# A table of places for the steps of five engines in a four-block graph network

**Trace summary.** How to read it: one execution, slowest core, us unless ns; L and a number is a source line. 1 busy time by engine, 2 the same in 40 slices (tenths; PEclk the granted TensorE clock), 3 DMA queues, 4 the chain that set the end, 5 groups by cost and what they waited for, 6 DMA issues and landing times.

```text
span 2264.3 us, 38206 instructions
## 1 busy us (share of the span) xinstructions
PE 1795.1 (79%) x13328; PEld 1510.5 (67%) x13328; DVE 1678.4 (74%) x4347; ACT 1283.9 (57%) x3089; POOL 481.1 (21%) x539
## 2 busy tenths in 40 slices
PE   2668887887878888887887888788787887888775
PEld 2556766776666767766776676677666676676664
DVE  4358777787878778787777868777787877868674
ACT  1237465574746557475565746556475565746563
POOL 0212130222214022221402213022221302213010
PEclk8789899898989989998898888988988998999997
DMA  3031231304123140312204123130312204122030
GB/s 116 0 107 38 80 75 50 86 20 117 39 71 74 37 110 20 116 39 70 66 20 117 38 80 75 51 86 20 114 41 70 66 20 117 38 89 67 20 85 10
DMA packets 73310, 144.58 MB, mean 64 GB/s; under 512 B 10528, under 2 KB 29728, under 8 KB 73120
## 3 DMA queue, kind: packets, MB, share of 16 engines
q1 hardware_dynamic: 73120, 142.13, 23.5%
HBM read 66.59 MB, written 8.39 MB: 33 GB/s over the span
## 4 chain that ended last, share of the span: by engine, by line
PE 45%; DVE 21%; issue 13%; ACT 13%; POOL 5%; DMA 1%; SPq 1%; DVEq 0%; POOLq 0%; ACTq 0%
PE front L513 12%; PE turned L653 5%; PE front L502 3%; DVE probsT_lo L940 3%; PE front L503 3%; PE front L504 3%; PE mixed L668 3%; DVE masked L934 3%; ACT probsT_hi L1082 3%; ACT masked L1075 2%; PE front L552 2%; ACT fT_hi L1021 2%; DVE norm_r_stats L747 2%; POOL x L1203 2%; PE front L495 2%
## 5 line engine op out<-in xcount | busy, mean ns | idle before, releaser
L940 DVE SCALAR_TENSOR_TENSOR probsT_lo<-turned,probsT_hi 128x512 f16<-128x512 f32 x512 | 352.4, 688 | 99.4 <-ACT probsT_hi L1082 90.3
L653 PE MATMUL turned<-ident,masked 128*128 128x128 f32 x2048 | 354.6, 300 | 54.7 <-ACT masked L1075 54.6
L1075 ACT ACTIVATE masked<-masked,minus_top 128x512 f32<-128x512 f32 x512 | 370.2, 723 | 16.6
L934 DVE CUSTOM_DVE_ANT_0 masked<-back,adj_b 128x512 f32<-128x512 f32 x512 | 348.4, 681 | 31.9 <-PE back L646 27.1
L646 PE MATMUL back<-k_stack,q_stack 128*128 128x512 f32 x512 | 253.2, 500 | 126.6 <-DVE top L934 117.8
L1082 ACT ACTIVATE probsT_hi<-turned 128x512 f16<-128x512 f32 x512 | 296.4, 579 | 58.0 <-PE turned L653 57.9
L653 PEld LDWEIGHTS turned<-ident,masked 128*128 128x128 f32 x2048 | 237.9, 152 | 79.3 <-ACT masked L1075 72.7
L668 PE MATMUL mixed<-v_parts,probsT_hi 128*128 128x96 bf16 x2048 | 256.9, 217 | 27.7 <-DVE probsT_lo L940 22.2
L668 PEld LDWEIGHTS mixed<-v_parts,probsT_hi 128*128 128x128 f16 x2048 | 180.4, 102 | 138.9 <-issue 69.1
L1073 ACT ACTIVATE minus_top<-top 128x1 f32<-128x1 f32 x512 | 102.5, 200 | 294.0 <-DVE top L934 291.4
L668 PE MATMUL mixed<-v_parts,probsT_lo 128*128 128x96 bf16 x2048 | 252.3, 215 | 0.0
(11 more groups left out here) (179 smaller groups left out, 4656.0 us busy)
## 6 DMA issues: line engine op xcount, KB each, us to landing
adjT_f<-in_adjT SPq DMA_DIRECT2D x16, 1024.0 KB, 6.4
adj_f<-in_adj SPq DMA_DIRECT2D x16, 1024.0 KB, 8.6
adj_b<-in_adj SPq DMA_DIRECT2D x16, 1024.0 KB, 11.3
q_stack<-bT_hi SPq DMA_DIRECT2D x128, 128.0 KB, 2.4
q_stack<-bT_lo SPq DMA_DIRECT2D x128, 128.0 KB, 2.4
k_stack<-g_hi SPq DMA_DIRECT2D x128, 128.0 KB, 2.4
k_stack<-g_lo SPq DMA_DIRECT2D x128, 128.0 KB, 2.4
x<-in_x SPq DMA_DIRECT2D x16, 512.0 KB, 3.9
```

Source lines behind the costliest of these rows:

```text
L653: last = nc.tensor.transpose(turned.tile(t)[:, cols(k)], masked[:, t % SLOTS, cols(k)], ident[:])
L934: back.drain(nv.tensor_tensor_reduce(out=masked[:, t % SLOTS], in0=back.tile(u)[:], in1=adj_b[:, t % 4], scale=1.0, scalar=-3e38, op0=ALU. ...
L940: turned.drain(nv.scalar_tensor_tensor(probsT_lo[:, t % 2], turned.tile(t)[:], PROB_SCALE, probsT_hi[:, t % 2], ALU.mult, ALU.subtract), t)
L1075: act(masked[:, t % SLOTS], masked[:, t % SLOTS], ACT.Exp, bias=minus_top[:, t:t + 1], accum_out=prob_sum[:, t:t + 1]).then_inc(exp_done.s ...
```

**Old kernel.**

| | before |
|---|---|
| median of 3 runs | 2262.13 us (2258.29 to 2266.9) |
| profiled execution | 2266.11 us, span 2264.3 us |
| TensorE matmul (PE) busy | 1795.1 us, 79% |
| TensorE weight load (PEld) busy | 1510.5 us, 67% |
| VectorE (DVE) busy | 1678.4 us, 74% |
| ScalarE (ACT) busy | 1283.9 us, 57% |
| GpSimd (POOL) busy | 481.1 us, 21% |
| granted TensorE clock, mean | 0.894 |
| chain that ended last | PE 45%, DVE 21%, issue 13%, ACT 13%, POOL 5% |

**Computes.**

```python
def reference(x, adj, ...):                # x (16, 512, 256), adj (16, 512, 512), about 2% nonzero
    h = relu(layernorm(x))                 # block 0: weighted mean over neighbours
    agg = einsum('bij,bjf->bif', adj, h) / maximum(sum(adj, -1), 1e-6)
    x = x + relu(concat([h, agg]) @ W.T)
    h = relu(layernorm(x))                 # block 1: two hypergraph convolutions, H = (adj != 0)
    r = relu(Dn * (H @ (Be * (H.T @ (h @ W1.T)))) + b1)
    y = Dn * (H @ (Be * (H.T @ (layer_norm(r, gamma, beta) @ W2.T)))) + b2
    x = x + y + h
    h = relu(layernorm(x))                 # block 2: attention, 8 heads of 32
    scores = einsum('bhqd,bhkd->bhqk', q, k) * SCALE * (adj + adj)
    ctx = einsum('bhqk,bhkd->bhqd', softmax(scores), v)
    x = x + ctx @ Wo.T + bo
    h = relu(layernorm(x))                 # block 3: graph convolution with the normalised mask
    return x + tanh(norm(adj) @ (h @ W) + b)
```

**Change tried.** The lists FRONT, HEAD, TAIL, PACE and FRONT_SLOT and the function that merged them are replaced by one table, WHEN. For each engine it names each step (a stage and its number) and its place, counted from a zero in the attention of the same batch. The length of the period is the number of steps of the engine (144 on TensorE, 134 on VectorE), and the steps of all batches are sorted by batch times period plus place. Every step of the tables, the attention tiles too, so has a place of its own. SyncE's loads are split into four steps, which with the stacks and the store are sorted in the same way; the load of adjT waits for the drained front banks in its own right, and the first load of adj_b for the weights. The bodies of the steps on the other engines are the same. The diff, with FRONT, HEAD, TAIL and FRONT_SLOT left out:

```diff
+WHEN = {
+    "tensor": {
+        "turn0": [-167, -166],
+        "project0": [-153, -152, -150, -148],
+        "aggregate0": [-144, -139, -128, -127],
+        "edges1": [-108, -102],
+        "nodes1": [-94, -90],
+        "expand1": [-81, -79, -72, -68],
+        "turn1": [-64, -63, -56, -55],
+        "contract1": [-49, -48, -45, -44],
+        "edges2": [-37, -34],
+        "nodes2": [-29, -28],
+        "turn2": [-21, -20],
+        "queries": [-17, -16],
+        "keys": [-13, -12],
+        "values": [-11, -10],
+        "scores": [-7, -5, -3, -2, 1, 3, 6, 10, 14, 18, 23, 25, 26, 31, 33, 41, 43, 44, 48, 51, 58, 59, 64, 68, 69,
+            73, 84, 85, 87, 91, 102, 103],
+        "probs": [-1, 2, 4, 7, 11, 13, 20, 22, 27, 29, 32, 35, 37, 40, 45, 49, 53, 55, 60, 62, 66, 70, 75, 78, 82,
+            86, 92, 94, 97, 105, 106, 109],
+        "context": [8, 9, 12, 15, 19, 21, 24, 28, 30, 34, 38, 39, 46, 47, 52, 56, 57, 61, 67, 71, 74, 77, 79, 83,
+            90, 93, 98, 101, 104, 108, 111, 112],
+        "turn_ctx": [113, 114],
+        "output2": [117, 118],
+        "turn3": [119, 120],
+        "project3": [125, 126],
+        "aggregate3": [129, 130],
+    },
+    "vector": {
+        "norm0": [-160],
+        "masks": [-158, -157, -151, -145],
+        "turn0": [-152, -148],
+        "edge_masks": [-133, -122, -116, -105],
+        "aggregate0": [-129, -120, -115, -113],
+        "update0": [-125, -117, -114, -110],
+        "norm1": [-108],
+        "edges1": [-90, -88],
+        "nodes1": [-81, -79],
+        "expand1": [-73, -70, -65, -62],
+        "norm_r": [-59],
+        "turn1": [-57, -56, -52, -51],
+        "contract1": [None, -43, None, -42],
+        "edges2": [-36, -34],
+        "nodes2": [-31, -30],
+        "norm2": [-25],
+        "turn2": [-20, -19],
+        "queries": [-13, -12],
+        "keys": [-8, -7],
+        "keep": [-6],
+        "values": [-5, -4],
+        "value_parts": [-3, -1],
+        "scores": [-2, 0, 2, 3, 6, 8, 10, 15, 16, 25, 27, 33, 34, 37, 40, 42, 45, 48, 49, 54, 57, 58, 62, 65, 66,
+            71, 76, 80, 84, 85, 90, 93],
+        "probs": [4, 7, 11, 13, 22, 23, 28, 30, 32, 35, 38, 39, 41, 43, 47, 50, 52, 56, 59, 63, 67, 68, 73, 74, 79,
+            81, 86, 88, 89, 94, 96, 97],
+        "weigh": [31, 36, 51, 60, 70, 87, 95, 99],
+        "turn_ctx": [101, 102],
+        "output2": [105, 106],
+        "norm3": [107],
+        "turn3": [112, 113],
+        "project3": [118, 119],
+        "aggregate3": [124, 125],
+    },
+    "scalar": {
+        "apply0": [-129, -128],
+        "turn0": [-124, -121],
+        "project0": [-111, -110, -108, -107],
+        "apply1": [-88, -86],
+        "split1": [-85, -83],
+        "edges1": [-77, -72],
+        "nodes1": [-66, -64],
+        "expand1": [-51, -50, -49, -47],
+        "turn1": [-46, -45, -40, -39],
+        "contract1": [None, -32, None, -31],
+        "edges2": [-26, -24],
+        "norm2": [-18],
+        "turn2": [-14, -13],
+        "queries": [-9, -8],
+        "keys": [-5, -4],
+        "keep": [-3],
+        "scores": [0, 4, 5, 7, 8, 11, 12, 15, 16, 19, 20, 27, 28, 31, 35, 36, 40, 41, 44, 47, 49, 51, 53, 55, 56,
+            65, 67, 71, 74, 76, 79, 81],
+        "probs": [3, 6, 9, 10, 13, 14, 17, 18, 22, 25, 29, 30, 33, 34, 38, 39, 42, 46, 48, 50, 52, 54, 57, 61, 66,
+            68, 72, 73, 75, 80, 82, 84],
+        "turn_ctx": [86, 87],
+        "norm3": [88],
+        "turn3": [92, 93],
+        "project3": [98, 99],
+        "aggregate3": [102, 103],
+    },
+    "gpsimd": {
+        "norm0": [-26],
+        "norm1": [-18],
+        "split1": [-17, -16],
+        "edges1": [None, -15],
+        "norm_r": [-14],
+        "norm2": [-11],
+        "keep": [-8],
+        "value_parts": [-7, -5],
+        "base2": [-6],
+        "norm3": [1],
+        "aggregate3": [4, 5],
+    },
+    "sync": {
+        "load_adj": [-27],
+        "load_x": [-24],
+        "load_adjT": [-23],
+        "load_adj_b": [-16],
+        "stack": [-13, -12, -10, -8],
+        "store": [-2],
+    },
+}
+
+
+def in_order(engine, batches):
+
+    steps = [(stage, n, when) for stage, times in WHEN[engine].items() for n, when in enumerate(times)
+             if when is not None]
+    period = len(steps)
+    return [(stage, b, n) for _, stage, b, n in sorted(
+        (b * period + when, stage, b, n) for stage, n, when in steps for b in range(batches))]
+
+
...
-PACE = {
-    "tensor": [("scores", 1), ("context", -3), ("probs", -1)],
-    "vector": [("scores", 0), ("probs", -2), ("weigh", -3)],
-    "scalar": [("scores", 0), ("probs", -1)],
-    "gpsimd": [],
-}
-BEFORE, AFTER = 1, 3
...
-    step = []
-    for stage, ahead in pace:
-        u = t + ahead
-        if 0 <= u < NT and stage != "weigh":
-            step.append(("back", stage, u))
-        if 0 <= u < NT and stage == "weigh" and u % 4 == 3:
-            step.append(("back", stage, u // 4))
-    return step
-
-
-def body(engine, groups):
-
-
-
-    slots = ([[s] for s in HEAD]
-             + [attention_step(t, PACE[engine]) for t in range(-BEFORE, NT + AFTER)]
-             + [[s] for s in TAIL])
-    slots[len(HEAD) + BEFORE].append(("back", "value_parts", 1))
-    order, done = [], 0
-    for i, slot in enumerate(slots):
-        order += slot
-        while done < len(FRONT) and (FRONT_SLOT[engine][done] <= i or i == len(slots) - 1):
-            order.append(("front", *FRONT[done]))
-            done += 1
-    return [s for s in order if s[0] in groups]
-
-
-
...
         def program(eng, engine, steps):
 
-
-
-            def run(i, groups):
-                for group, name, n in body(engine, groups):
-                    if name in steps:
-                        steps[name](i + GROUPS[group], n)
-
-            run(-1, ["front"])
-            run(0, ["back", "front"])
-            for i in range(1, B - 1):
-                run(i, ["late", "back", "front"])
-            run(B - 1, ["late", "back"])
-            run(B, ["late"])
+            for stage, b, n in in_order(engine, B):
+                steps[stage](b, n)
 
         def cols(t):
             return slice(t * P, (t + 1) * P)
@@ -431,18 +459,26 @@
             for dst, src in WEIGHTS:
                 sp.dma_start(dst[:] if not isinstance(dst, bass.AP) else dst, src).then_inc(loaded, DMA)
 
-            def load_front(b):
+            def load_x(b, _):
                 for k in range(2):
                     wait_for_earlier_batches(sp, front.drained[k], b)
                 sp.dma_start(x1[:], x_v[b]).then_inc(x_loaded.semaphore, DMA)
+
+            def load_adjT(b, _):
                 wait_for_earlier_batches(sp, edge_masks_done, b)
+                for k in range(2):
+                    wait_for_earlier_batches(sp, front.drained[k], b)
                 sp.dma_start(adjT_f[:], adjT_v[b]).then_inc(adjT_loaded.semaphore, DMA)
+
+            def load_adj(b, _):
                 wait_for_earlier_batches(sp, masks_done, b)
                 sp.dma_start(adj_f[:], adj_v[b]).then_inc(adj_loaded.semaphore, DMA)
                 sp.dma_start(edge_w[:], adj[b, 0].partition_broadcast(P)).then_inc(edge_w_loaded.semaphore, DMA)
 
-            def load_back(b):
-                if not (isinstance(b, int) and b == 0):
+            def load_adj_b(b, _):
+                if b == 0:
+                    sp.wait_ge(ready, READY)
+                else:
                     for t in (NT - 2, NT - 1):
                         back.wait_drained(sp, b - 1, B_SCORES + t)
                 sp.dma_start(adj_b[:], adj_v[b]).then_inc(adj_b_loaded.semaphore, DMA)
@@ -463,26 +499,12 @@
                                      src[HD * j:HD * (j + 1)].bitcast(F32)).then_inc(
                                          stacked[j % 2].semaphore, DMA)
 
-            def store(b):
+            def store(b, _):
                 wait(sp, result_done, b, 2)
                 sp.dma_start(out_v[b], x3[:]).then_inc(stored.semaphore, DMA)
 
-            def back_half(b):
-                load_back(b)
-                for j in range(PER_TILE):
-                    stack(b, j)
-                    if j == 0 and not (isinstance(b, int) and b == 0):
-                        store(b - 1)
-
-            load_front(0)
-            sp.wait_ge(ready, READY)
-            load_front(1)
-            back_half(0)
-            for i in range(1, B - 1):
-                load_front(i + 1)
-                back_half(i)
-            back_half(B - 1)
-            store(B - 1)
+            program(sp, "sync", {"load_x": load_x, "load_adjT": load_adjT, "load_adj": load_adj,
+                                 "load_adj_b": load_adj_b, "stack": stack, "store": store})
             wait(sp, stored, B - 1, DMA)
 
 
```

More of the change, by code:

```diff
@@ L81, in drain @@
         instruction.then_inc(self.drained[u % 2].semaphore, 1)
[L87 to L111, removed]
@@ L112 @@
-GROUPS = {"late": -1, "back": 0, "front": 1}
-NT = 32
-PACE = {
-    "tensor": [("scores", 1), ("context", -3), ("probs", -1)],
```

(28 more changed lines are left out.)

**After the run.** The edit saved 6.3% of the run time.

The changed kernel takes 2120.96 us (median, 2113.35 to 2124.22) against 2263.26 us before, here over four runs; the ratio is 0.9368, with a 95% interval of 0.9336 to 0.94. That is 142 us, over twice the 67 us forecast.

A forecast was written before the change was run, and what follows sets the result against it. The prediction took the kernel as bound by waits between engines in fixed orders, no engine being full. Saving about 4.2 us of TensorE's 11.6 us of waits in each of 16 batches gave 2262 - 67 = 2195 us, range 2110 to 2268.

The forecast's parts named there:

- 67 us forecast: Whole kernel: the predicted saving, 16 batches times about 4.2 us, taking 2262 us to 2195 us.
- The lead of the scores: Attention on TensorE: newest score product mostly three tiles ahead of the probabilities' transpose instead of two, acting on 11.6 us of waits.
- two waits of TensorE: TensorE in attention: waits for VectorE to drain a score bank, 8.1 us a batch, and for exponentials, 3.5; together 11.6.
- The size: TensorE's two attention waits: about 4.2 us a batch saved, a little over a third of 11.6 us.
- the busy times stay: All engines: no arithmetic added or removed, so TensorE stays busy 109.7 us and VectorE 104.0 in a 133 us stretch.
- What stays: TensorE: turn3 still follows output2 directly, so its 6.8 us wait for the normalised tile remains.
- VectorE's wait for the weight row: VectorE: the 2.8 us wait should go, mostly off the path, as the adjacency load moves to the batch before.
- the sum: Whole kernel: 16 batches times 4.2 us is 67 us, and 2262 - 67 = 2195 us.

**Why the prediction was right in direction and too small.**

**The main cause.** The time falls because the attention steps of TensorE, VectorE and ScalarE were placed together with the steps of the other blocks, as one agreed order. Neither half does it. With the table's places for all other steps and the old attention order the kernel took 2253 us, 0.5% under the kernel before; with the old places and the table's attention order it took 2496 us, 10% over it; with both, and SyncE's old program, 2095 us. The engines must also agree with each other: with the table throughout but the old attention order on VectorE and ScalarE it took 2406 us, with the old order on TensorE alone 2166 us, with the old order on all three 2253 us. So under the new places the attention order is worth 158 us (2253 - 2095), and the dearer mixture lies 153 us above the old order and 311 above the new one.

**Why they must agree.** A tile of attention goes back and forth between the three engines through two score banks, three slots of masked scores and two banks of transposed probabilities. An engine can run ahead of its neighbour by no more than that. One place in the old order shows it. The score product of 696.05 us had waited 2.44 us for a bank, with transposes and products of block 0 queued behind it, since VectorE was on a cast of 2.82 us. VectorE's timeline before:

```profile
691.08 0.69 DVE L934 CUSTOM_DVE_ANT_0 masked<-back,adj_b 128x512 f32<-128x512 f32 x1 [0.16 <-issue]
...
692.57 2.82 DVE L916 CAST v_parts<-ctx_n 128x1024 bf16<-128x1024 f32 x1 [0.79 <-POOL ctx_n L1194]
695.31 0.68 DVE L934 CUSTOM_DVE_ANT_0 masked<-back,adj_b 128x512 f32<-128x512 f32 x1
```

The Trainium skill states, in "TensorE: Matmul & The Clock Gate", section "Architectural detail: the array is 16× 32×32, not 1× 128×128", that ScalarE and VectorE take their queues strictly in order, and that TensorE's queue can pull weight loads ahead of matmuls. The trace agrees for VectorE and TensorE: VectorE began nothing between the cast at 692.57 us and the next score tile at 695.31, and no matmul that stood behind the held score began before it. That the other mixtures stall in the same way is argued from the totals of their waits.

**The lead of the scores: right place, wrong reason.** This is the first step that failed. The prediction named two waits of TensorE, 8.1 us a batch for score banks and 3.5 us for the exponentials, and said that a lead of three tiles instead of two, with the front's steps at other places, acts on them. They did go, to 0.3 and 1.3 us. But the lead isn't what removed them, and in the table it is three at only 16 of the 32 transposes and two or less at 15. The table's attention order between the old places, its lead included, made the kernel 10% slower, and TensorE's wait for score banks rose from 117.8 us in the whole span to 144.6. With the whole table but the old lead on TensorE that wait was 10.5 us; with the table on TensorE but the old attention order on VectorE and ScalarE it was 252.2 us. So the banks come free in time when VectorE and ScalarE take their attention steps in the order that fits the new places. The wait for the exponentials was 54.6 us before and 21.9 with the new places and the old attention order: it went without a longer lead too.

**The size: the term that failed.** The prediction took 4.2 us a batch, a little over a third of the two waits, and no row gave that share; the period fell by 9.8 us, from 132.7 to 122.9. That TensorE's idle time fell by about what was taken, 4.0 us, is luck: the two waits fell by 10.0 us, and the waits at the context products grew from 0.7 us to 6.5, 1.5 of them for the moved store. The second step that failed is "the busy times stay". TensorE's busy time fell by 6.0 us a batch, as the granted clock rose from 0.91 to 0.96 in a stretch without gaps over 2 us in attention. VectorE's fell by 4.2 us; three kinds of instruction that mostly no longer run beside GpSimd's account for 3.4 us in the mean of all batches (below). How much of the 9.8 us these shorter busy times cause, and how much they only go with, stays open.

**A faster clock alone gains nothing.** It is tempting to add 4.0 us of idle and 6.0 us of faster matmuls and call the second the gap's other price. With TensorE's three longest waits for score banks in the old order (2.44, 2.86 and 2.07 us) filled by transposes whose output is not read, the clock rose from 0.894 to 0.93 and the time stayed at 2264 us. There the score still began when VectorE freed its bank, and TensorE's wait for the exponentials rose from 54.6 to 67.0 us. Nor is VectorE's shorter busy time enough by itself: with the new places and the old attention order it was 1633.8 us against 1678.4 before, and the kernel gained 0.5%; and with the store put back VectorE was 11 us busier than in the changed kernel (1628.6 against 1617.4) and the kernel 27 us faster. Whether either is worth time in the new order, where the chain lies more on TensorE, was not tried.

**What stays: right.** The wait of turn3 for the normalised tile is 6.9 us a batch after, 6.8 before. VectorE's wait for the weight row went, and it was off the path: SyncE's old program brings 42.5 us of it back and takes 2095 us, and the table with only the store in its old place has none of it and takes 2094 us.

**What the sum lacked.** SyncE's new order costs 26 us, and all of it is the store. It stands behind the second stack, so GpSimd, which must see the store done before it writes the next x3, waits 5 us a batch (77.4 us in all), and the third part of V, which the first context product needs, stands behind that wait in its queue. TensorE stands 24.6 us in all ahead of those products. With the store put back behind the first stack, and all else as in the change, the kernel took 2094 us instead of 2121, and that wait of TensorE was gone.

**What to carry to other kernels.**

When engines pass tiles through two or three buffers, an order is a property of all of them together: moving a part of the steps to a better order cost 6 and 10% here, where moving all of them gained 7%, so such changes are to be tried whole and judged by the stretch, not by one engine's idle time. A filled gap and a faster clock were worth nothing here while the neighbour set the pace. And a step on a queue that looks free, such as a store, is to be checked for who waits for it and what stands behind that waiter.

**What the runs showed of the hardware.**

In the kernel before, TensorE's granted clock fell to half, the lower of its two levels (1.2 and 2.4 GHz), not only in the long wait of 6.84 us but also behind gaps of 2.07, 2.44 and 2.86 us. In the stretch of the changed kernel from 575 to 698 us it stayed at full speed behind gaps of up to 1.53 us. The length of the gap alone doesn't settle it: in other batches of that run it stayed at 1.00 from 783.5 to 787.0 us, behind a gap of 2.23 us, and was 0.65 in the mean from 1534.4 to 1537.6 us, behind one of 1.68 us. The same eight products took 3.12 us behind a gap, at a granted clock of 0.61 from 698.0 to 701.2 us, and 1.90 us behind fillers, at 1.00 from 697.8 to 700.0 us.

VectorE is slowed by GpSimd's work beside it. The rows of two casts of the same form, the mask's diagonal and the edge weights in the kernel before:

```profile
L916 DVE CAST v_parts<-ctx_n 128x1024 bf16<-128x1024 f32 x16 | 38.8, 2426 | 10.7 <-POOL ctx_n L1194 10.7
L803 DVE SCALAR_TENSOR_TENSOR m_lo<-adj_f,ident 128x128 fp32r<-128x128 f32 x64 | 33.5, 524 | 0.0
...
L825 DVE SCALAR_TENSOR_TENSOR edge_inv<-edge_size,inv_tmp 128x4 f32<-128x4 f32 x16 | 15.6, 977 | 0.6
...
L922 DVE CAST v_parts<-ctx_n 128x1024 bf16<-128x1024 f32 x16 | 11.1, 694 | 1.5
```

And in the changed kernel:

```profile
L825 DVE SCALAR_TENSOR_TENSOR m_lo<-adj_f,ident 128x128 fp32r<-128x128 f32 x64 | 18.4, 287 | 0.0
...
L938 DVE CAST v_parts<-ctx_n 128x1024 bf16<-128x1024 f32 x16 | 13.2, 824 | 6.1 <-POOL ctx_n L1216 6.1
...
L847 DVE SCALAR_TENSOR_TENSOR edge_inv<-edge_size,inv_tmp 128x4 f32<-128x4 f32 x16 | 2.6, 162 | 0.6
```

The cast of 2.82 us at 692.57 us ran beside GpSimd's addition of 2.35 us that began at 692.49 us; in the changed kernel, where that addition waits for the store, the mean is 824 ns instead of 2426, and with the store put back it is 1930. With the diagonal (524 to 287 ns, four a batch) and the edge weights (977 to 162 ns) that is 1.6 + 0.9 + 0.8 = 3.4 us a batch, rounded. The Trainium skill's "GPSIMD Engine Reference" states in its table of specifications that GpSimd shares its SBUF interfaces with VectorE and contends with VectorE's instructions in a two-port mode or with two SBUF inputs. The trace agrees, with 2426 against 694 ns for one form; it doesn't show in which mode the cast ran.
